# Batches of 24 edge tiles instead of 20 in a graph layer, with five PSUM banks for the edge features

### What is the reference?

```python
h = jnp.maximum(_layernorm(x, axis=-1), 0.0)          # x: 6250 nodes x 96
ea = edge_attr @ W_edge.T + b_edge                    # 106250 edges x 96
msg = jax.nn.relu(h[src] + ea)
aggr = jax.ops.segment_sum(msg, dst, num_segments=N_NODES)   # dst is sorted
g = (1.0 + eps) * h + aggr
g = jax.nn.relu(g @ W1.T + b1)
return x + (g @ W2.T + b2)
```

### What was edited?

A batch has 24 tiles, two sides of 12, in place of 20. A batch's tiles are now cut into groups of five without regard to sides (5, 5, 5, 5, 4), and each group has a PSUM bank, a semaphore for its edge load and one for its gathers. There are 34 batches of 24, then 10 and 4. The fifth bank comes from the two preparation banks, of which one stays; the small matmul of the tail moves from ahead of the first batch to the second round of the loop, and a transposed step waits for the use of the step before. The first batch gathers 24 raw tiles.

```diff
-SIDE_TILES = 10
+SIDE_TILES = 12
-HALF_TILES = 5
+GROUP_TILES = 5
-LAST_SIDES = (8, 5, 2)
+LAST_SIDES = (5, 2)
-RAW_PARTS = ((0, 10), (10, 20))
+RAW_PARTS = ((0, 10), (10, SIDES * SIDE_TILES))
...
+    groups = [[(k, min(k + GROUP_TILES, n)) for k in range(0, n, GROUP_TILES)] for n in tiles_of]
+    def used_by(c, g, ring):
+        return next((b for b in range(c - ring, -1, -ring) if g < len(groups[b])), None)
...
-        edge_ps = [[psum(f"edge_ps{s}{i}", [128, BANK]) for i in range(2)] for s in range(SIDES)]
-        prep_ps = [psum(f"prep_ps{s}", [128, BANK]) for s in range(2)]
+        edge_ps = [psum(f"edge_ps{g}", [128, BANK]) for g in range(GROUPS)]
+        prep_ps = psum("prep_ps", [128, BANK])
...
             def load_edges(c):
-                for i, (s, t0, t1) in enumerate(halves[c]):
...
+                for g, (k0, k1) in enumerate(groups[c]):
+                    if c >= SLOTS and g >= 1:
+                        sp.wait_ge(gather_in[c % SLOTS][g - 1], 16 * gathers_to[c][g - 1])
+                    sp.dma_start(edge_in[c % SLOTS][0:D, k0 * EDGE_TILE:k1 * EDGE_TILE],
+                                 edges_of(c, k0, k1 - k0)).then_inc(edges_in[c % SLOTS][g], 16)
...
             for c in range(1, BATCHES):
-                for s, t0, t1 in halves[c]:
-                    if c >= SLOTS:
-                        pool.wait_ge(added, adds_to[c - SLOTS] + half_at[c - SLOTS][(s, t0)] + 1)
-                    for t in range(t0, t1):
-                        gather(h_table, c, s, t)
+                for g, (k0, k1) in enumerate(groups[c]):
+                    last_use = used_by(c, g, SLOTS)
+                    if last_use is not None:
+                        pool.wait_ge(added, adds_to[last_use] + g + 1)
+                    for k in range(k0, k1):
+                        gather(h_table, c, k)
...
             def turn_base(k):
...
-                if k >= 2:
-                    pe.wait_ge(base_put, k - 1)
+                    pe.wait_ge(bounds_ready, 2)
+                else:
+                    pe.wait_ge(base_put, k)
...
+                if c == 1:
+                    pe.wait_ge(bounds_ready, 2)
+                    pe.wait_ge(tail_in, 16)
+                    pe.matmul(tail_ps[0:TAIL, :], edge_tail_in[:], w_edge[:], start=True, stop=True).then_inc(tail_edge_done, 1)
                 if c >= 1:
                     sum_windows(c - 1)
```

More of the change, by code:

```diff
@@ L60, in gnn_layer @@
     first_tile = [sum(tiles_of[:c]) for c in range(BATCHES)]
[L61 to L65, removed]
+    groups = [[(k, min(k + GROUP_TILES, n)) for k in range(0, n, GROUP_TILES)] for n in tiles_of]
+    GROUPS = max(len(g) for g in groups)
+    adds_to = [sum(len(g) for g in groups[:c]) for c in range(BATCHES + 1)]
+    def used_by(c, g, ring):
+        return next((b for b in range(c - ring, -1, -ring) if g < len(groups[b])), None)
+    gathers_to = [[sum(groups[b][g][1] - groups[b][g][0] for b in range(c % SLOTS, c + 1, SLOTS) if g < len(groups[b]))
+                   for g in range(len(groups[c]))] for c in range(BATCHES)]
+    loads_to = [[sum(g < len(groups[b]) for b in range(c % SLOTS, c + 1, SLOTS)) for g in range(len(groups[c]))]
+                for c in range(BATCHES)]
     NP, RUN = NODE_PARTS, NODE_RUN
@@ L76, in gnn_layer @@
     assert BASE_FROM + BASES <= HIDDEN_ONES_AT < BATCHES and Z_SPLIT % NODE_RUN == 0
-    assert 0 < TAIL and HALF_TILES * D <= BANK and (RUN - 1) * D + WINDOW <= BANK and BASE_COLS * NP <= BANK
+    assert 0 < TAIL and GROUP_TILES * D <= BANK and (RUN - 1) * D + WINDOW <= BANK and BASE_COLS * NP <= BANK
     spread = engine_spread(NP)
@@ L163, in gnn_layer @@
         x_again_in = sem("x_again_in")
-        edges_in = [[[sem(f"edges_in{b}{s}{i}") for i in range(2)] for s in range(SIDES)] for b in range(SLOTS)]
-        gather_in = [[[sem(f"gather_in{b}{s}{i}") for i in range(2)] for s in range(SIDES)] for b in range(SLOTS)]
+        edges_in = [[sem(f"edges_in{b}{g}") for g in range(GROUPS)] for b in range(SLOTS)]
+        gather_in = [[sem(f"gather_in{b}{g}") for g in range(GROUPS)] for b in range(SLOTS)]
         tail_in = sem("tail_in")
@@ L193, in gnn_layer @@
         iota_ps = const_ps[:, 0:WINDOW]
-        tail_ps = prep_ps[0][:, 0:D]
-        bounds_ps = prep_ps[1][:, 0:2 * BOUND_ROWS]
-        z_banks = [[agg_ps, prep_ps[0]], [prep_ps[1], const_ps]]
+        tail_ps = prep_ps[:, 0:D]
+        bounds_ps = prep_ps[:, WINDOW:WINDOW + 2 * BOUND_ROWS]
+        z_banks = [[agg_ps, prep_ps], [edge_ps[4], const_ps]]
         def chunk_of(c):
@@ L203, in edges_of @@
             return edge_t[:, first:first + count * EDGE_TILE]
-        loads_to = [{(s, t0): sum((s, t0) in half_at[k] for k in range(c % SLOTS, c + 1, SLOTS))
-                     for (s, t0, _) in halves[c]} for c in range(BATCHES)]
         N_WEIGHTS = 2
@@ L276, in _, with gather @@
                            allow_small_or_imprecise_dtypes=True).then_inc(iota_made, 1)
-            def gather(table, c, s, t):
-                at = (s * SIDE_TILES + t) * D
-                tile = first_tile[c] + s * side[c] + t
+            def gather(table, c, k):
+                at = k * D
+                tile = first_tile[c] + k
                 nc.gpsimd.indirect_dma_start(
@@ L282, in gather @@
                     in_offset=bass.IndirectOffsetOnAxis(ap=src_all[:, tile:tile + 1], axis=0),
-                ).then_inc(gather_in[c % SLOTS][s][t // HALF_TILES], 16)
+                ).then_inc(gather_in[c % SLOTS][k // GROUP_TILES], 16)
             pool.wait_ge(src_first_in, 16)
-            first = [(s, t) for s in range(SIDES) for t in range(side[0])]
-            for s, t in first:
-                gather(x, 0, s, t)
+            first = range(tiles_of[0])
+            for k in first:
+                gather(x, 0, k)
             pool.wait_ge(src_rest_in, 16)
@@ L334, in _ @@
             for c in range(BATCHES):
-                for i, (s, t0, t1) in enumerate(halves[c]):
-                    act.wait_ge(added, adds_to[c] + i + 1)
-                    part = msg[c % 2][:, (s * side[c] + t0) * D:(s * side[c] + t1) * D]
+                for g, (k0, k1) in enumerate(groups[c]):
+                    act.wait_ge(added, adds_to[c] + g + 1)
+                    part = msg[c % 2][:, k0 * D:k1 * D]
                     nc.scalar.activation(part, part, ACT.Relu).then_inc(relu_done, 1)
@@ L355, in edge_features @@
             def edge_features(c):
[L356 to L364, removed]
+                for g, (k0, k1) in enumerate(groups[c]):
+                    pe.wait_ge(edges_in[c % SLOTS][g], 16 * loads_to[c][g])
+                    last_use = used_by(c, g, 1)
+                    if last_use is not None:
+                        pe.wait_ge(added, adds_to[last_use] + g + 1)
+                    for k in range(k0, k1):
+                        mm = pe.matmul(edge_ps[g][:, (k - k0) * D:(k - k0 + 1) * D],
+                                       edge_in[c % SLOTS][:, k * EDGE_TILE:(k + 1) * EDGE_TILE], w_edge[:],
                                        start=True, stop=True)
@@ L376, in _ @@
             pe.wait_ge(ones_set, 1)
-            pe.wait_ge(tail_in, 16)
-            pe.matmul(tail_ps[0:TAIL, :], edge_tail_in[:], w_edge[:], start=True, stop=True).then_inc(tail_edge_done, 1)
             edge_features(0)
@@ L386, in turn_base @@
                     pe.wait_ge(tail_added, 1)
-                if k >= 2:
-                    pe.wait_ge(base_put, k - 1)
+                    pe.wait_ge(bounds_ready, 2)
+                else:
+                    pe.wait_ge(base_put, k)
                 for j in range(j0, j1):
-                    mm = pe.transpose(prep_ps[k % 2][0:D, (j - j0) * NP:(j - j0 + 1) * NP],
+                    mm = pe.transpose(prep_ps[0:D, (j - j0) * NP:(j - j0 + 1) * NP],
                                       h_all[:, j * D:(j + 1) * D], ident[0:NP, 0:NP])
@@ L449, in _ @@
                 for i in range(RUN):
-                    mm = pe.matmul(edge_ps[c % 2][c // 2 % 2][0:NP, i * D:i * D + WINDOW], hidden[:, (c * RUN + i) * NP:(c * RUN + i + 1) * NP],
+                    mm = pe.matmul(edge_ps[c % 4][0:NP, i * D:i * D + WINDOW], hidden[:, (c * RUN + i) * NP:(c * RUN + i + 1) * NP],
                                    w2[:], start=True, stop=True)
@@ L525, in raw_var @@
                 k0, k1 = RAW_PARTS[k]
[L526 to L529, removed]
+                for g, (a, b) in enumerate(groups[0]):
+                    if k0 <= a < k1:
+                        dve.wait_ge(gather_in[0][g], 16 * gathers_to[0][g])
+                        for n in range(a, b):
                             last = nc.vector.bn_stats(raw_stats[:, n, :], gathered[0][:, n * D:(n + 1) * D])
@@ L637, in put_base @@
                 nc.vector.scalar_tensor_tensor(
-                    acc_nodes[:, j0:j1, :], prep_ps[k % 2][0:D, 0:(j1 - j0) * NP].rearrange("f (j p) -> f j p", p=NP),
```

(7 more changed lines are left out.)

### What did one profiled run look like?

One profiled execution on the slowest core, in us unless ns is written; L12 is line 12 of the kernel. 1 busy time (PEld: TensorE's weight loads), 2 busy tenths in 40 slices (PEclk: granted clock), 3 DMA queues, 4 the chain that ended last, 5 costly groups with the idle time before them and its releaser, 6 DMA issues.

```text
span 1296.6 us, 10289 instructions
## 1 busy us (share of the span) xinstructions
PE 660.9 (51%) x3518; PEld 560.1 (43%) x3518; DVE 318.2 (25%) x535; ACT 125.3 (10%) x227; POOL 786.0 (61%) x838
## 2 busy tenths in 40 slices
PE   0335555554544455555555455535445545554668
PEld 0234444444434444444444444425434434444566
DVE  5901222222222222231111122201211111221242
ACT  4000100000000010000000001000000000010004
POOL 6565666666666566666666656665666666567420
PEclk9997666666666666666666666665666666665578
DMA  7422222222222222232322222232222222222232
GB/s 194 121 61 61 69 65 64 73 65 72 66 72 65 62 70 64 64 73 65 73 64 73 65 61 71 65 75 51 73 65 71 66 72 64 63 70 71 48 99 75
DMA packets 51038, 93.38 MB, mean 72 GB/s; under 512 B 17477, under 2 KB 20361, under 8 KB 50987
## 3 DMA queue, kind: packets, MB, share of 16 engines
q1 hardware_dynamic: 24395, 51.87, 14.8%
q0 software_dynamic: 26592, 40.85, 14.2%
HBM read 87.85 MB, written 4.80 MB: 71 GB/s over the span
## 4 chain that ended last, share of the span: by engine, by line
PE 46%; issue 41%; another core or an unknown queue 7%; DVE 5%; DVEq 1%; DMA 0%; SPq 0%; ACT 0%
PE agg_ps L412 28%; PE edge_ps L363 15%; PE prep_ps L390 1%; PE edge_ps L450 1%; DVE stats L488 1%; DVE select L573 1%; PE prep_ps L435 0%; DVEq L602 0%; DVE acc L583 0%; DVE gathered L541 0%; DVE h_all L518 0%; DVE acc L598 0%; DMA x_all<-x_dram 0%; PE agg_ps L435 0%
## 5 line engine op out<-in xcount | busy, mean ns | idle before, releaser
L280 POOL DMA_INDIRECT gathered<-h_table,src_all x810 | 765.2, 945 | 434.4 <-issue 234.7
L412 PE MATMUL agg_ps<-select,msg 128*96 128x128 f32 x1660 | 388.0, 372 | 408.7 <-issue 396.0
L412 PEld LDWEIGHTS agg_ps<-select,msg 128*96 128x96 f32 x1660 | 309.8, 234 | 501.0 <-issue 493.0
L363 PE MATMUL edge_ps<-w_edge,edge_in 97*128 97x96 f32 x1660 | 238.5, 297 | 124.9 <-issue 113.2
L363 PEld LDWEIGHTS edge_ps<-w_edge,edge_in 97*128 97x128 f32 x1660 | 226.4, 215 | 123.6 <-issue 123.4
L651 DVE TENSOR_TENSOR msg<-edge_ps,gathered 128x480 f32<-128x480 f32 x168 | 97.8, 644 | 730.3 <-remote 726.3
L338 ACT ACTIVATE msg<-msg 128x480 f32<-128x480 f32 x168 | 95.5, 598 | 1113.8 <-DVE msg L651 1113.8
L573 DVE TENSOR_TENSOR select<-const_ps,dst_rel 128x2560 f32<-128x2560 f32 (+3 forms) x44 | 120.4, 2737 | 7.1 <-issue 6.7
L612 DVE TENSOR_SCALAR dst_rel<-dst_rel 128x20 f32<-128x20 f32 (+3 forms) x43 | 8.8, 205 | 191.1 <-remote 105.9
L390 PE MATMUL prep_ps<-ident,h_all 125*96 125x125 f32 x50 | 18.8, 384 | 53.0 <-issue 53.0
L390 PEld LDWEIGHTS prep_ps<-ident,h_all 125*96 125x96 f32 x50 | 7.8, 163 | 56.8 <-issue 56.8
(11 more groups left out here) (60 smaller groups left out, 89.9 us busy)
## 6 DMA issues: line engine op xcount, KB each, us to landing
edge_in<-edge_t_dram SPq DMA_DIRECT2D x164, 240.0 KB
gathered<-h_table,src_all POOLq DMA_INDIRECT x810
x_all<-x_dram SPq DMA_DIRECT2D x5, 420.0 KB
h_table<-h_all SPq DMA_DIRECT2D x5, 420.0 KB
h_all<-x_dram SPq DMA_DIRECT2D x1, 2100.0 KB
out_dram<-h_all SPq DMA_DIRECT2D x10, 210.0 KB
dst_by_row<-dst_rows_dram SPq DMA_DIRECT2D x1, 480.0 KB
dst_all<-dst_tiles_dram SPq DMA_DIRECT2D x1, 415.5 KB
```

The source lines that it names most:

```text
L280: nc.gpsimd.indirect_dma_start(out=gathered[c % SLOTS][:, at:at + D], out_offset=None, in_=table, in_offset=bass.IndirectOffsetOnAxis(ap=s ...
L363: mm = pe.matmul(edge_ps[s][t0 // HALF_TILES][:, (t - t0) * D:(t - t0 + 1) * D], edge_in[c % SLOTS][:, tile * EDGE_TILE:(tile + 1) * EDGE_ ...
L412: mm = pe.matmul(agg_ps[0:D, s * WINDOW:(s + 1) * WINDOW], msg[c % 2][:, tile * D:(tile + 1) * D], select[:, tile, :], start=(t == 0), sto ...
```

### How long did it take before?

| | before |
|---|---|
| median time of 3 runs | 1296.77 us |
| profiled execution, its own time | 1298.44 us |
| its span in the trace | 1296.6 us |
| GpSimd busy | 786.0 us (61%) |
| TensorE matmuls busy | 660.9 us (51%) |
| VectorE busy | 318.2 us (25%) |
| ScalarE busy | 125.3 us (10%) |
| mean DMA rate | 72 GB/s |
| gathers from the table, L280 | 810, 945 ns each |
| idle time of GpSimd before those gathers | 434.4 us |
| adds of features and rows, L651 | 168, 644 ns of five tiles |

### What happened to the run time?

The kernel now needs 3.1% more time.

The change made the kernel slower: 1336.1 us median (1332.61 to 1339.94, ten runs) against 1297.26 us (1286.46 to 1302.34, ten runs), a ratio of 1.0313, 95% interval 1.0281 to 1.0345. The profiled execution took 1338.81 us, with a span of 1337.0 us.

A forecast was written before the change was run, and what follows sets the result against it. The prediction took the order gather, add, next gather on GpSimd as the bound: 1297, minus 35 for fewer waits, plus 8 for start and end, gives 1270 us, with 1250 to 1310 in 8 of 10 cases.

The forecast's parts named there:

- the order gather, add, next gather: On GpSimd: adds free the slots for the next gathers; a batch costs 24.95 us of issuing plus about 4.4 us gap.
- If a wait stays at 5.0 us, 33 cost 165 us, 35 less: GpSimd's waits for an add: 33 instead of 40, each still 5.0 us, saving 35 us.
- The terms for the start and the end: Four more raw tiles, a wider select at the start, a last full batch of 24: 6 to 10 us together.
- One preparation bank instead of two costs nothing: At a step's base: no cost, since it is added while TensorE still does edge features.
- The other side: TensorE lacks room for 12 passes of a 24-tile batch: 36.0 us a batch, about 1320 us; slower by over 1%: 0.19.

### Why was the prediction wrong?

**The main cause.** A batch of 24 tiles has 96 passes on TensorE in place of 80, and TensorE completes little while GpSimd issues gathers (with plain loads of the same size in their place it ran without a sparse stretch, and the kernel took 561.12 us); what the longer batch adds is done after the gathers have stopped, while GpSimd waits. Its wait per batch grew from 5.0 to 7.1 us (199.7 us in 40 waits to 233.8 in 33), which took more than the seven waits saved. Shown from both sides: with the 24 tiles kept in gathers and adds, but TensorE's passes cut to those of 20 tiles, the waits were 182.9 us and the kernel took 1284.19 us instead of 1336.1; with the new code at batches of 20 it took 1291.15 us, as before.

**What bounds the kernel, the order gather, add, next gather: half right.** GpSimd sets the pace, as forecast: its first to last gather took 1229.7 us of a span of 1337.0. But the adds of rows and edge features, which free the slots that it waits for, don't follow from the gathers just issued. The slots are two deep, so that before the change the adds at 630.50 us, 3.8 us after the last gather of a batch, took rows that had been gathered from 572.66 to 597.3 us; from 600 to 601.5 us no transfer ran any more. The adds of all four groups ran together, and what they had left to wait for was the signal of the edge features on TensorE, whose last pass had started 20 us earlier:

```profile
572.66 0.94 POOL L280 DMA_INDIRECT gathered<-h_table,src_all  x1 [4.77 <-DVE msg L651]
...
596.37 0.94 POOL L280 DMA_INDIRECT gathered<-h_table,src_all  x1 [0.30 <-issue]
...
610.62 0.24 PE L363 MATMUL edge_ps<-w_edge,edge_in 97*128 97x96 f32 x1 [0.81 <-issue]
```

The forecast didn't name what releases the adds. The clue stood in the same timeline: TensorE went from sparse to dense passes at the moment at which the adds began (630.36 and 630.50 us).

**"If a wait stays at 5.0 us, 33 cost 165 us, 35 less": the step that failed.** The wait was taken for a fixed price of a batch; the 33 waits cost 233.8 us. Such a wait ends with TensorE's signal for the edge features, and two things make that late. The first isn't work but a hold: before the change the adds started 3.7 to 3.9 us after the last gather in nearly every batch, though the last edge pass was recorded as over 8 to 26 us earlier. It stays even when TensorE has next to nothing to do: with 26 passes in a batch the kernel still took 1272.98 us, and GpSimd waited 164.3 us. The second is work: after the change the adds started as the last edge pass was recorded as over, 5.3 to 6.9 us after the last gather, since passes were left then. This part grows with the batch: with 24 tiles a wait was 5.5 us with 80 passes and 7.1 with 96, in 33 waits 51 us. The 0.5 us from 5.0 to 5.5 came with the 24 tiles and isn't explained.

**The terms for the start and the end: right.** Put at 6 to 10 us by judgement, they came to 3.9 us at the start (first gather from the table 47.63 instead of 43.72 us) and 6.1 us at the end.

**One preparation bank instead of two costs nothing: right.** With batches of 20 the new arrangement measured 0.9983 of the kernel before (0.9943 to 1.0024).

**The other side was seen, at the right place, and too small.** The strongest way to a slower kernel was that the longer sparse stretch of TensorE wouldn't hold the additional passes, 36.0 us a batch and 1320 us. From the gathers' start at 116.39 us to that at 1253.63 us, 31 batches, a batch took 36.69 us, and the kernel 1336.1. Its own figures, 0.032 us more for each of 830 tiles and the 8 us that the forecast put on the start and the end, add up to about 1332 us. A slower kernel was given a chance of 0.19 only. The rows spoke for it more than that: TensorE was never seen idle for want of work in that batch, only sparse, which spoke against room for 16 more passes.

**What stays open.** Whether TensorE's passes themselves run slowly under the gathers, or run and only complete late, can't be told from starts: the profile's ends of matmuls are modelled. The Trainium skill, "Perfetto Trace Analysis", section "Tensor Engine Instruction (MATMUL, LD_WEIGHTS)", says that the end shown for a matmul is an estimate, and that its semaphore moves only when PSUM has acknowledged the write; the trace agrees that the two lie apart, by 63.6 us at most in what was read here. By what the gathers of GpSimd reach TensorE, by their issuing or by their packets, wasn't tried, and the runs that point to them (a fifth of the gathers, 16 rows, plain loads) are one execution each.

### What carries over to other kernels?

A gap that returns once in every batch isn't a fixed cost until something shows it: find what ends it, and ask if that work grows with the batch. Where GpSimd issues indirect gathers back to back, don't count on TensorE beside them: cut them to a fifth in a trial, or put plain loads of the same size in their place, and see if TensorE's passes close up. Where a row's wait says "remote" or "issue" and another engine begins a dense burst at the same moment, look for a cause that both share. And look up in the code which batch an operation works on before calling the one that ran just ahead of it its cause.

### What did the runs show of the hardware?

- Back-to-back indirect gathers by GpSimd, 1.25 us apart, delayed TensorE's signals, though not at once: before the change the signal of sums recorded as over at 605.48 us reached VectorE at 605.52, 3.5 us after the first gather of the batch, but that of the edge features, recorded as over at 610.86, only at 630.50, 3.8 us after the last. In the run with 26 passes in a batch, with up to 72 gathers in a row, signals came while gathers ran as well, up to 62 us late. Plain loads of the same size by ScalarE's queue, at nearly three times the rate (184 against 64 GB/s), left no sparse stretch: 561.12 us against 1336.1.
- The number of gathers counts, not their rows: with 16 rows instead of 128, in as many packets, the kernel took 1428.34 us.
- A signal to TensorE came through at once where one was read, and its passes started close together; only the signal back was late. In the run with 26 passes in a batch, 41 us into a run of gathers, TensorE started its sums at 616.91 us, 0.14 us after the end of VectorE's addition that they wait for, and all 16 passes are recorded within 3.7 us. VectorE's next step, which waits for them, came 55.6 us after that:

```profile
616.49 0.28 DVE L603 TENSOR_TENSOR acc<-acc,agg_ps 96x128 f32 x1
...
616.91 3.70 PE L413 MATMUL agg_ps<-select,msg 128*96 128x128 f32 x16 [28.43 <-issue]
...
676.19 0.18 DVE L617 TENSOR_SCALAR dst_rel<-dst_rel 128x24 f32<-128x24 f32 x1 [33.72 <-remote]
```

- In the sparse stretch the granted clock fell with it: 0.50 from 655 to 667 us after the change, that is 1.2 GHz, and 0.78 over the burst from 633.6 to 644 us.
